# Selective scan on one core: one scan instruction over two states in the blocks that start from zero, z projected late through x's PSUM bank, and a reordered opening

## The chip, the cores and the metric

One core of one Trainium2 chip runs the whole program in one launch. The metric is device time in microseconds (us), lower is better; a time is the median of several runs. The engines are PE (TensorE), DVE (VectorE), ACT (ScalarE), POOL (GpSimd) and SP (SyncE, which issues the DMAs). Each executes its own instructions in program order and waits on semaphores.

## The reference, cut to what matters

The program is two layers over 2 sequences of 1024 tokens, D = 512: causal attention with 32 heads and a masked dense layer, then a selective state-space layer and a mixture of low-rank experts. The change lies in the state-space layer:

```python
x, z = split(h @ in_proj_w)                       # DIN = 1024 each
x = silu(causal_conv4(x, conv_w, conv_b))
dt, Bm, Cm = split(x @ x_proj_w.T)                # R = 32, N = 16, N = 16, each rmsnorm'ed
dt = softplus(dt @ dt_proj_w.T + dt_bias)
def step(h, inp):                                 # h: [B, 1024, 16], zero at token 0
    x_t, dt_t, B_t, C_t = inp
    dA = exp(dt_t[..., None] * A)                 # A = -exp(A_log)
    h = dA * h + dt_t[..., None] * B_t[:, None, :] * x_t[..., None]
    return h, einsum('bdn,bn->bd', h, C_t)
y = (scan(step) + x * D) * silu(z)
```

## The kernel before, in words

The token stream is cut into NB = 4 blocks of 512 tokens, k = 0 to 3. Blocks 0 and 2 begin a sequence, so their scans start from zero; blocks 1 and 3 go on from a kept state. In a block, channels lie on partitions: MT = 8 tiles, m = 0 to 7, of 128 channels. A tile has NS = 16 states n. T = 8k + m counts tiles. In every tile, for each n:

- ACT writes the decay `exp(dt * A[n])` (128x512) to a PSUM bank (L1764, "da" below). Three banks are used in turn, `DA_SLOT`.
- DVE writes `u * B[n]` for two states at once to `dbx`, a ring of RING = 4 buffers (`drive`, L2036); for n in `POOL_DRIVES` = 4, 5, 12, 13 POOL does it, one state at a time (L1860).
- DVE runs the recurrence over the 512 tokens as one scan instruction (L2062) into `hs`, a ring of 4. In blocks 0 and 2 its initial value is the constant 0.0, in 1 and 3 a column of `state`, which ACT keeps from the block before (L1726).
- POOL multiplies by C: `hc = hs * C[n]` (L1872), ring of HC_RING = 8; it follows each `hc` of n = 0, 1, 8, 9 with the drive of n + 4, and the `hc` of n = 11 with the next tile's `u = dt * x` (`take_u`, L1851).
- PE adds the 16 `hc` in a PSUM bank with an identity matmul (L1496).

Beside that, a tile carries the next block's x (PE L1360, ACT copies, three DVE convolution taps L1923, silu on ACT L1597), this block's z (PE L1376, silu L1592), the softplus of the next tile's dt (PE L1406, ACT L1644 to L1648, DVE `steps` L1931) and the gate of the tile before (DVE L1939), which ends one tile and is used below to mark tiles. ACT copies u to PSUM at n = 15, ahead of the da of n = 15 (`copy_u`, L1655). Each engine's order is written out by hand in its `turn`. For k below 3 ACT's two silus of a tile, with their two table loads, stand at its n = 14; PE's z stands at n = 3 to 6 and has a PSUM bank of its own.

These waits matter below. A scan of state n needs its da, its `dbx` (`s.dbx` or, from POOL, `s.dbp`), and `hc` of state n - 4 done, since it writes over that buffer of `hs`. A drive needs the scan of its slot's former user. POOL's `hc` needs the scan's semaphore `s.h`, which is raised when the scan instruction ends.

The opening, ahead of block 0, takes 16 token tiles through two layer norms (DVE L2085, L2093, L2108 and statistics), transposes them, and makes the first block's x, convolution, B, C and dt. It goes through the steps in a fixed pattern, one token tile and one step at a time, and ends with a chain through all engines to the first drive.

## Time and profile before

| | us |
|---|---|
| median of 3 runs | 2193.57 (2190.50 to 2195.39) |
| the profiled execution, its own time | 2186.21 |
| its span in the trace | 2184.4 |
| opening, first token tile on DVE to first drive | 927.5 to 1023.7 |
| block 0, first drive to block 1's | 1023.7 to 1263.2 |
| block 1 | 1263.2 to 1506.8 |
| block 2 | 1506.8 to 1745.8 |
| block 3 and the tail | 1745.8 to 2184.4 |

| busy over the span | us | share |
|---|---|---|
| PE | 1906.2 | 87% |
| DVE | 1682.3 | 77% |
| ACT | 1237.9 | 57% |
| POOL | 988.6 | 45% |

The shares are means over stages with different limits. In a timeline row, the first number is the start, the second the time from the first instruction's start to the last one's end, xN the count, and the brackets hold the idle time before it and what ended it. Instructions of one engine overlap a little at their ends, so the distance between starts (the pitch) is what an instruction costs, not its duration.

### The profile page before, as it was taken

What the parts mean: (1) busy time and instruction counts of PE and PEld (TensorE: products, weight loads), DVE (VectorE), ACT (ScalarE), POOL (GpSimd) and SP (SyncE); (2) the same over time, 40 slices, a digit from 0 to 9 for tenths busy, and PEclk for the clock granted to TensorE, in tenths of its full rate; (3) what the DMA queues carried; (4) which work ended last, traced back from release to release, by engine and by line L of the source; (5) the groups of instructions that cost most, each with busy time, mean ns of one, the idle gap of its engine ahead of it and who ended that gap; (6) DMA issues with size and microseconds to landing.
All of it is one profiled execution on the core that took longest, in us unless ns stands there. A gap on an engine that the chain in (4) does not pass through costs nothing. (4 is left out here: it accounts for less than half of the span.)

```text
span 2184.4 us, 28918 instructions
## 1 busy us (share of the span) xinstructions
PE 1906.2 (87%) x7500; PEld 813.9 (37%) x7500; DVE 1682.3 (77%) x2483; ACT 1237.9 (57%) x2576; POOL 988.6 (45%) x775
## 2 busy tenths in 40 slices
PE   5899999999999879847988888888888888888895
PEld 2344444344444335423333333333333333333442
DVE  6678578567776337596999999998999889899542
ACT  2266665555665722146667656665767656666453
POOL 1000000000000011132999889998999887777321
PEclk9799999999999989978999999999999999999998
DMA  7254253341542232024101040005000341110400
GB/s 188 52 86 86 49 93 72 62 85 38 86 75 62 78 121 70 10 77 183 53 21 30 23 186 29 24 24 222 26 28 24 114 148 34 49 39 30 130 25 20
DMA packets 105513, 155.70 MB, mean 71 GB/s; under 512 B 15182, under 2 KB 69198, under 8 KB 101151
## 3 DMA queue, kind: packets, MB, share of 16 engines
q1 hardware_dynamic: 105375, 154.08, 26.2%
q8 instruction: 60, 0.98, 0.2%
q14 instruction: 78, 0.64, 0.1%
HBM read 119.47 MB, written 34.08 MB: 70 GB/s over the span
## 5 line engine op out<-in xcount | busy, mean ns | idle before, releaser
L1872 POOL TENSOR_TENSOR hc<-hs,work 128x512 f32<-128x512 f32 x512 | 672.4, 1332 | 137.2 <-DVE hs L2062 124.8
L1496 PE MATMUL ps<-hc,identity 128*128 128x512 f32 x1024 | 544.4, 636 | 94.3 <-POOL hc L1872 87.7
L1764 ACT ACTIVATE ps<-dts,na 128x512 f32<-128x512 f32 x512 | 346.2, 683 | 181.2 <-DVE hs L2062 179.3
L531 ACT ACTIVATE probs<-ps 128x512 f32<-128x512 f32 (+1 forms) x608 | 316.6, 577 | 222.8 <-PE ps L421 134.5
L1496 PEld LDWEIGHTS ps<-hc,identity 128*128 128x128 f32 x1024 | 185.7, 197 | 416.2 <-POOL hc L1872 260.6
L2062 DVE TENSOR_TENSOR_SCAN hs<-ps,state,dbx 128x512 f32<-128x512 f32 x256 | 318.2, 1270 | 16.4 <-ACT ps L1764 13.9
L2062 DVE TENSOR_TENSOR_SCAN hs<-ps,dbx 128x512 f32<-128x512 f32 x256 | 304.4, 1210 | 15.9 <-ACT ps L1764 7.5
L721 POOL TENSOR_TENSOR t_sin<-q_swap,cos_sin 128x512 f32<-128x512 f32 x32 | 41.6, 1301 | 601.0 <-DVE q_swap L608 601.0
L645 DVE TENSOR_REDUCE mx<-ps 128x1 f32<-128x512 f32 (+3 forms) x432 | 271.4, 666 | 35.7 <-PE ps L385 19.7
L2036 DVE TENSOR_TENSOR dbx<-ps,work 128x1024 f32<-128x1024 f32 x192 | 231.0, 1203 | 12.0 <-ACT ps L1655 12.0
L385 PE MATMUL ps<-k,q 96*128 96x512 bf16 (+3 forms) x768 | 228.5, 337 | 8.9 <-DVE mx L645 5.3
L645 DVE TENSOR_REDUCE nm<-ps 128x1 f32<-128x384 f32 (+3 forms) x176 | 105.9, 640 | 157.7 <-PE ps L388 156.4
L418 PE MATMUL ps<-q,k 99*128 99x512 bf16 (+3 forms) x768 | 211.3, 328 | 16.5 <-ACT probs L531 5.2
L352 PE MATMUL ps<-tokens,weights 128*128 128x512 f32 (+1 forms) x384 | 202.8, 621 | 10.3 <-ACT q_raw L483 6.5
L432 PE MATMUL ps<-probs,va 128*32 128x512 f32 (+3 forms) x1536 | 159.1, 497 | 5.4 <-ACT probs L531 4.9
L1860 POOL TENSOR_TENSOR dbx<-u_sb,work 128x512 f32<-128x512 f32 x128 | 162.8, 1272 | 1.3 <-issue 1.3
L385 PEld LDWEIGHTS ps<-k,q 96*128 96x128 bf16 x768 | 74.5, 98 | 166.3 <-DVE mx L645 92.2
L1376 PE MATMUL ps<-tokens,weights 128*128 128x512 f32 x256 | 131.6, 596 | 0.0
L891 POOL TENSOR_TENSOR work<-x_sb,up 128x512 f32<-128x512 f32 x16 | 20.2, 1265 | 236.7 <-DVE up L924 236.7
L1360 PE MATMUL ps<-tokens,weights 128*128 128x512 f32 x256 | 121.7, 621 | 5.6 <-DVE dts L1931 2.9
L418 PEld LDWEIGHTS ps<-q,k 99*128 99x128 bf16 x768 | 72.9, 98 | 117.4 <-ACT probs L531 63.4
L388 PE MATMUL ps<-mask_b,ident_b 128*128 128x128 bf16 x512 | 101.8, 225 | 1.1 <-issue 1.1
(201 smaller groups left out, 2479.4 us busy)
## 6 DMA issues: line engine op xcount, KB each, us to landing
work<-bc_d SPq DMA_DIRECT2D x32, 1024.0 KB, 14.6
weights<-in_w_in SPq DMA_DIRECT2D x64, 256.0 KB, 2.7
split_parts<-parts SPq DMA_DIRECT2D x32, 384.0 KB, 5.1
k<-split_parts SPq DMA_DIRECT2D x96, 128.0 KB, 4.5
q<-split_parts SPq DMA_DIRECT2D x96, 128.0 KB, 4.4
y_d<-yo SPq DMA_DIRECT2D x32, 256.0 KB, 2.1
weights<-in_w_qkv SPq DMA_DIRECT2D x8, 768.0 KB, 4.7
probs<-in_L_attn_x SPq DMA_DIRECT2D x4, 1024.0 KB, 12.2
```

The source lines that it names most:

```text
L352: mm = pe.matmul(pr_ps, w3[:, par, w, k, :], xnT[:, k, tokens(base, tb)], start=(k == 0), stop=(k == KC - 1))
L385: mm = pe.matmul(bank[:, y * w:y * w + w], q6[0:QK, head, i * P:i * P + P], k6[0:QK, head, BLK * p:BLK * p + w], start=True, stop=not diag)
L418: mm = pe.matmul(slot[:, y * w:y * w + w], k6[:, head, j * P:j * P + P], q6[:, head, hi - w:hi], start=True, stop=not diag)
L432: mm = pe.matmul(o_ps[VW * h:VW * h + VW, lo:hi], va[:, j, VW * h:VW * h + VW], probs[:, j % 2, h, lo:hi], start=(j == 0), stop=(n in COPY ...
L531: act.activation(probs[:, j % 2, h:h + heads, hi - w:hi], st_ps[u % SLOTS][:, 0:heads * w].rearrange("p (x n) -> p x n", x=heads), ACT.Exp ...
L645: dve.tensor_reduce(out, bank[:, 0:heads * w].rearrange("p (x n) -> p x n", x=heads), AX.X, ALU.max, negate=True).then_inc(a.max_rd, 1)
L1496: pe.matmul(ps[:, PY, :], keep.ident[:], hc[:, n % HC_RING, :], start=False, stop=(n == NS - 1)).then_inc(s.ys, 1)
L1764: act.activation(ps[:, PDA + DA_SLOT[n], :], dts[:, par, :], ACT.Exp, scale=col(na, m, n)).then_inc(s.da, 1)
L1860: pool.tensor_tensor(dbx[:, n % RING, :], u_sb[:], bcb[:, n, :], ALU.mult).then_inc(s.dbp, 1)
L1872: pool.tensor_tensor(hc[:, n % HC_RING, :], hs[:, n % RING, :], bcb[:, NS + n, :], ALU.mult).then_inc(s.hc, 1)
L2036: dve.tensor_tensor(dbx[:, n % RING:n % RING + 2, :], u.unsqueeze(1).broadcast_to([P, 2, BLK]), bcb[:, n:n + 2, :], ALU.mult).then_inc(s.d ...
L2062: dve.tensor_tensor_scan(hs[:, n % RING, :], ps[:, PDA + DA_SLOT[n], :], dbx[:, n % RING, :], 0.0 if zero_start else col(state, m, n), ALU ...
```

## The change

- In blocks 0 and 2 (`in_pairs`), DVE scans states n - 1 and n in one instruction over 1024 columns, at odd n. The decay of the first token of the odd state is a zero column in PSUM, so the recurrence begins anew there: ACT writes columns 1 to 511 of odd states only, and two memsets ahead of each such block set the column. `s.h` rises by 2 when the long scan ends.
- For k below 3 the da has four PSUM banks, n % 4 (`da_home`). The fourth is z's: z now goes through x's bank PX at n = 9 to 12 (`Z_LATE`), after the softplus has been read from it, and PE's next x waits for the silu of z.
- ACT's silus of tile T move from its n = 14 to n = 2 of tile T + 1, the gate on DVE from n = 2 to n = 3, `count_x` on PE from n = 15 to n = 8 of the next tile (the last tile of a block excepted).
- The opening does its first four token tiles as a block with rings of 4, then follows a written order `OPENING`; two more convolution buffers are borrowed, and the tail steps stand between the last token tiles. The B and C loads of block 0 wait for the pieces they overwrite, not for all.
- Three tiles of each block, not one, are unrolled ahead of the loop.

```diff
-PY, PU, PDA, PXP, PX, PZ = 0, 1, 2, 5, 6, 7
+PY, PU, PDA, PXP, PX, PZ = 0, 1, 2, 7, 6, 5
+OPENING = "sxxsxssxsxsxssxsxsxssxsxsxsssxsqxrxxdxx"
+FIRST_BACK = (3, 4, 3)
...
+        def start(first_block, x2_tile, step, more):
+            first_block()
+            walk(OPENING, {"x": lambda n: x2_tile(TB + n), "s": lambda n: step(*divmod(n, 4)), **more})
...
+def in_pairs(k):
+    return k % SPB == 0 and k < LAST
+def da_home(k, n):
+    return DA_SLOT[n] if k == LAST else n % RING
+def da_back(k, m, n):
+    if k < LAST:
+        return RING
+    return FIRST_BACK[n] if m == 0 and n < len(FIRST_BACK) else DA_BACK[n]
...
 # DVE
+                def scan(k, m, n):
+                    T = k * MT + m
+                    dve.wait_ge(s.da, T * NS + n + 1)
+                    if n in POOL_DRIVES:
+                        dve.wait_ge(s.dbp, T * NPD + pool_drives(n + 1))
+                    else:
+                        dve.wait_ge(s.dbx, T * (NS - NPD) + drives(n + 1))
+                    if n >= RING or from_on(T, 1):
+                        dve.wait_ge(s.hc, T * NS + n + 1 - RING)
...
+                    states = 2 if in_pairs(k) else 1
+                    h, home = (n + 1 - states) % RING, PDA + da_home(k, n + 1 - states)
...
+                    dve.tensor_tensor_scan(row(hs, h), row(ps, home), row(dbx, h),
+                                           0.0 if k % SPB == 0 else col(state, m, n), ALU.mult, ALU.add).then_inc(s.h, states)
+                def zero_column(n):
+                    dve.memset(ps[:, PDA + n % RING, 0:1], 0.0).then_inc(s.zero, 1)
...
+                            if n % 2 or not in_pairs(k):
+                                scan(k, m, n)
+                        if last and n % RING % 2 and n >= NS - RING and k + 1 < LAST and in_pairs(k + 1):
+                            dve.wait_ge(s.h, T * NS + n + 1)
+                            zero_column(n)
...
-                        if scans and n == (3 if k == LAST else 2) and from_on(T, 1):
+                        if scans and n == 3 and from_on(T, 1):
                             gate(T - 1, 1 - par)
 # ACT
-                        if n == (10 if last else 14):
+                        if not first and n == 2:
+                            silus(k, m - 1, 1 - par)
...
+                        if last and px and n == 10:
                             silus(k, m, par)
...
                         if scans and not last and n == NS - 1:
                             copy_u(T + 1)
...
+                            back = da_back(k, m, n)
+                            if n >= back or from_on(T, 1):
+                                act.wait_ge(s.h, T * NS + n + 1 - back)
+                            since = n % 2 if in_pairs(k) else 0
...
+                            act.activation(ps[:, PDA + da_home(k, n), since:BLK], dts[:, par, since:BLK], ACT.Exp,
                                            scale=col(na, m, n)).then_inc(s.da, 1)
 # PE
+                            if from_on(T, 1):
+                                pe.wait_ge(s.zs, T)
...
-                        c = n - (Z_LATE if k == LAST else KC - 1)
+                        c = n - (KC - 1 if last and px else Z_LATE)
                         if pz and 0 <= c < KC:
                             project_z(k, m, par, c)
...
+                        else:
+                            pe.wait_ge(s.dts, T + 2)
+                    mm = pe.matmul(ps[:, PX, :], wzr[:, par, c, :], xnT[:, c, k * BLK:(k + 1) * BLK],
...
 # SP
+                        if j == 0:
+                            if i % 2:
+                                sp.wait_ge(i1.up, n + ROWS_AT_ONCE)
+                            else:
+                                sp.wait_ge(x2_store[n // ROWS_AT_ONCE], 16)
+                                sp.wait_ge(i1.xn, n + ROWS_AT_ONCE)
```

The code of POOL's `turn` is not changed.

How the order moves on DVE: one unrolled tile of block 0, from gate to gate. `dbx<-ps` is a drive, `hs<-ps,dbx` a scan, `acc` a tap, `dts` the steps, `yo` the gate. Before:

```order
L1939 TENSOR_TENSOR yo<-ps,sz 128x512
L2062 SCALAR_TENSOR_TENSOR hs<-ps,dbx 128x512 x2
L2036 TENSOR_TENSOR dbx<-ps,work 128x1024
L2062 SCALAR_TENSOR_TENSOR hs<-ps,dbx 128x512 x2
L2036 TENSOR_TENSOR dbx<-ps,work 128x1024
L2062 SCALAR_TENSOR_TENSOR hs<-ps,dbx 128x512
L1923 SCALAR_TENSOR_TENSOR acc<-pad,cw,acc 128x512
L2062 SCALAR_TENSOR_TENSOR hs<-ps,dbx 128x512
```

Now, from the same gate to the scan of the last four states:

```order
L1997 TENSOR_TENSOR yo<-ps,sz 128x512
L2094 TENSOR_TENSOR dbx<-ps,work 128x1024
L2116 SCALAR_TENSOR_TENSOR hs<-ps,dbx 128x1024
L2094 TENSOR_TENSOR dbx<-ps,work 128x1024
L2116 SCALAR_TENSOR_TENSOR hs<-ps,dbx 128x1024
L1981 SCALAR_TENSOR_TENSOR acc<-pad,cw,acc 128x512 x2
L2094 TENSOR_TENSOR dbx<-ps,work 128x1024
L2116 SCALAR_TENSOR_TENSOR hs<-ps,dbx 128x1024
L1981 SCALAR_TENSOR_TENSOR acc<-pad,cw,acc 128x512
L1989 SCALAR_TENSOR_TENSOR dts<-ps,keep_rows 128x512
L2116 SCALAR_TENSOR_TENSOR hs<-ps,dbx 128x1024
L2094 TENSOR_TENSOR dbx<-ps,work 128x1024
```

Two scans have become one, each drive stands between two long scans, and the first two taps follow each other directly; behind the last row come the long scans of states 12, 13 and of 14, 15, one after the other.

How the order moves on ACT: the end of a tile of block 0 and the start of the next. `ps<-dts,na` is a da, `ps<-u_sb` the copy of u, `state` the kept state; the rows with a table load and its silus are `silus`. Before:

```order
L1597 ACT_TABLE_LOAD
L1597 ACTIVATE xc<-acc 128x512
L1592 ACTIVATE sz<-ps 128x512
L1628 ACT_TABLE_LOAD
L1764 ACTIVATE ps<-dts,na 128x512
L1726 ACTIVATE state<-hs 128x1
L1655 ACTIVATE ps<-u_sb 128x512
L1764 ACTIVATE ps<-dts,na 128x512
```

Now:

```order
L1684 ACTIVATE ps<-u_sb 128x512
L1796 ACTIVATE ps<-dts,na 128x511
L1755 ACTIVATE state<-hs 128x1
L1796 ACTIVATE ps<-dts,na 128x512
L1755 ACTIVATE state<-hs 128x1
L1796 ACTIVATE ps<-dts,na 128x511
L1755 ACTIVATE state<-hs 128x1
L1627 ACT_TABLE_LOAD
L1627 ACTIVATE xc<-acc 128x512
L1622 ACTIVATE sz<-ps 128x512
L1656 ACT_TABLE_LOAD
```

The silus have moved behind the copy of u, the da of n = 15 and the next tile's first two da; the copy of u still stands ahead of the da of n = 15.

## Rows read from the trace of the kernel before

**Rows 1.** Busy time by stretch: us, then busy (x instructions) of PE, PEld, DVE, ACT, POOL
```profile
1300.00:1400.00 100.00, 88.73 (x188) 33.55 (x188) 98.14 (x96) 61.41 (x102) 91.87 (x72) 0.98 0.09 29
```

**Rows 2.** The page's costliest groups: busy, mean ns, idle before and its releaser
```profile
L1872 POOL TENSOR_TENSOR hc<-hs,work 128x512 f32<-128x512 f32 x512 | 672.4, 1332 | 137.2 <-DVE hs L2062 124.8
...
L2062 DVE TENSOR_TENSOR_SCAN hs<-ps,dbx 128x512 f32<-128x512 f32 x256 | 304.4, 1210 | 15.9 <-ACT ps L1764 7.5
```

**Rows 3.** Timeline of DVE, a tile of block 0, gate to gate
```profile
1117.26 0.67 DVE L1939 TENSOR_TENSOR yo<-ps,sz 128x512 f32<-128x512 f32 x1
...
1140.21 1.20 DVE L2036 TENSOR_TENSOR dbx<-ps,work 128x1024 f32<-128x1024 f32 x1
1141.60 1.22 DVE L2062 TENSOR_TENSOR_SCAN hs<-ps,dbx 128x512 f32<-128x512 f32 x1 [0.19 <-DVE dbx L2036]
1142.73 1.20 DVE L2036 TENSOR_TENSOR dbx<-ps,work 128x1024 f32<-128x1024 f32 x1
1143.85 2.33 DVE L2062 TENSOR_TENSOR_SCAN hs<-ps,dbx 128x512 f32<-128x512 f32 x2
1146.10 0.67 DVE L1939 TENSOR_TENSOR yo<-ps,sz 128x512 f32<-128x512 f32 x1
1146.68 2.33 DVE L2062 TENSOR_TENSOR_SCAN hs<-ps,dbx 128x512 f32<-128x512 f32 x2
1148.92 1.20 DVE L2036 TENSOR_TENSOR dbx<-ps,work 128x1024 f32<-128x1024 f32 x1
1150.04 2.33 DVE L2062 TENSOR_TENSOR_SCAN hs<-ps,dbx 128x512 f32<-128x512 f32 x2
```

**Rows 4.** Timeline of POOL, the same tile and the start of the next
```profile
1129.30 1.27 POOL L1860 TENSOR_TENSOR dbx<-u_sb,work 128x512 f32<-128x512 f32 x1
1130.54 1.70 POOL L1872 TENSOR_TENSOR hc<-hs,work 128x512 f32<-128x512 f32 x1
...
1135.88 1.27 POOL L1851 TENSOR_TENSOR u_sb<-dts,xc 128x512 f32<-128x512 f32 x1
1137.11 4.96 POOL L1872 TENSOR_TENSOR hc<-hs,work 128x512 f32<-128x512 f32 x4
1142.98 1.27 POOL L1872 TENSOR_TENSOR hc<-hs,work 128x512 f32<-128x512 f32 x1 [0.91 <-DVE hs L2062]
1144.21 1.27 POOL L1860 TENSOR_TENSOR dbx<-u_sb,work 128x512 f32<-128x512 f32 x1
...
1146.67 1.27 POOL L1860 TENSOR_TENSOR dbx<-u_sb,work 128x512 f32<-128x512 f32 x1
```

**Rows 5.** Timeline of ACT, the end of that tile
```profile
1133.21 1.28 ACT L1597 ACT_TABLE_LOAD   x1
...
1136.94 0.69 ACT L1764 ACTIVATE ps<-dts,na 128x512 f32<-128x512 f32 x1
...
1137.66 0.58 ACT L1655 ACTIVATE ps<-u_sb 128x512 f32<-128x512 f32 x1
1138.18 0.67 ACT L1764 ACTIVATE ps<-dts,na 128x512 f32<-128x512 f32 x1
```

**Rows 6.** Timeline of DVE, the end of the opening and the first tile
```profile
1004.83 4.79 DVE L1923 SCALAR_TENSOR_TENSOR acc<-pad,cw,acc 128x512 f32<-128x512 f32 x6 [3.91 <-ACT pad L1582]
...
1023.67 1.23 DVE L2036 TENSOR_TENSOR dbx<-ps,work 128x1024 f32<-128x1024 f32 x1 [2.12 <-ACT ps L1655]
...
1027.25 4.56 DVE L2062 TENSOR_TENSOR_SCAN hs<-ps,dbx 128x512 f32<-128x512 f32 x4
```

**Rows 7.** Timeline of DVE, a wait in block 1, and two gates of block 2
```profile
1378.85 2.54 DVE L2062 TENSOR_TENSOR_SCAN hs<-ps,state,dbx 128x512 f32<-128x512 f32 x2 [0.30 <-ACT ps L1764]
...
1570.53 0.67 DVE L1939 TENSOR_TENSOR yo<-ps,sz 128x512 f32<-128x512 f32 x1
...
1599.47 0.67 DVE L1939 TENSOR_TENSOR yo<-ps,sz 128x512 f32<-128x512 f32 x1
```

**Rows 8.** Timelines of POOL and DVE, the end of block 0
```profile
1261.21 1.27 POOL L1851 TENSOR_TENSOR u_sb<-dts,xc 128x512 f32<-128x512 f32 x1
...
1263.20 1.22 DVE L2036 TENSOR_TENSOR dbx<-ps,work 128x1024 f32<-128x1024 f32 x1 [3.29 <-ACT ps L1655]
```

More of the change, by code:

```diff
@@ L1069, in scan_stage, with soft_of @@
         dts = sb("dts", [P, 2, BLK])
-        soft = keep.rows
+        def soft_of(first):
+            return sz if first else keep.rows
         wxr = room[:, 0:2 * KC * P].rearrange("p (a c n) -> p a c n", a=2, n=P)
@@ L1162, in turns @@
                 return
-            apart = 3 if k == 0 else 1
+            apart = 3
             for m in range(apart):
@@ L1169, in turns, with pad_of, acc_of @@
             turn(k, MT - 1, 1)
-        def start(x2_tile, step):
-            for i in range(TB + X2_LAG + 2 * MT + 1):
-                x2_tile(i)
-                j = i - TB - X2_LAG + 1
-                if j >= 0:
-                    step(*divmod(j, 4))
+        def start(first_block, x2_tile, step, more):
+            first_block()
+            walk(OPENING, {"x": lambda n: x2_tile(TB + n), "s": lambda n: step(*divmod(n, 4)), **more})
+        def pad_of(k, m, par):
+            if k < 0 and m // 2 % 2:
+                return hc[:, 2 * par:2 * par + 2, :].rearrange("p a n -> p (a n)")[:, 0:BLK + CONV - 1]
+            return pad[:, par, :]
+        def acc_of(k, m, par):
+            return (yo if k < 0 and m // 2 % 2 else acc)[:, par, :]
         def x_bank(m):
@@ L1320, in _ @@
                 load(-1, 1, 1)
-                start(x2_tile, early)
-                load(0, 0, 0)
+                start(first_block, x2_tile, early, {"r": lambda n: load(0, 0, 0)})
                 broadcast(0)
@@ L1510, in turn @@
                             step_sizes(T + 1, 1 - par, False, px)
-                        if px and n == (9 if last else NS - 1):
-                            if first:
+                        if px and n == 8 and not first:
+                            if isinstance(m, int) and m == 1:
                                 pe.wait_ge(s.dt_in, k + 1)
                                 pe.wait_ge(s.bc_sb, k + 1)
+                            count_x(k, m - 1, 1 - par)
+                        if last and px and n == 9:
                             count_x(k, m, par)
@@ L1546, in early @@
                             project_x(-1, 2 * p + phase, phase, c, x_bank(phase))
-                    if p and phase == 1:
-                        for m in (2 * p - 2, 2 * p - 1):
-                            count_x(-1, m, m % 2)
-                start(x2_tile, early)
-                mean_square(-1)
-                step_sizes(0, 0, True, True)
+                    counted = p - 2 if p < MT // 2 and phase == 1 else p - 2 + phase if p == MT // 2 and phase < 2 else -1
+                    if counted >= 0:
+                        for i in range(2):
+                            count_x(-1, 2 * counted + i, i)
+                start(first_block, x2_tile, early, {"q": lambda n: mean_square(-1), "d": lambda n: step_sizes(0, 0, True, True)})
                 pe.wait_ge(i1.ev, T2)
@@ L1624, in silus @@
                         silu_x(k, m, par)
[L1625 to L1628 removed]
+                    silu_z(k, T)
+                    act.preload_act_table_set("natural_log_exp_and_others")
                 def select(q, m, par):
@@ L1883, in turn, with add_up, first_block @@
                         take_u(T + 1, 0, 0)
+                def add_up(t):
+                    pool.wait_ge(i1.up, t + 1)
+                    pool.tensor_tensor(x2[:, t, :], x2[:, t, :], up[:, t % RING, :], ALU.add).then_inc(i1.x2, 1)
+                def first_block():
+                    for t in range(TB):
+                        add_up(t)
                 def x2_tile(i):
-                    t = i - 1
-                    if 0 <= t < T2:
-                        pool.wait_ge(i1.up, t + 1)
-                        pool.tensor_tensor(x2[:, t, :], x2[:, t, :], up[:, t % 2, :], ALU.add).then_inc(i1.x2, 1)
+                    if TB <= i - 1 < T2:
+                        add_up(i - 1)
                 pool.memset(dtT[RK:RK + 1, :], 1.0).then_inc(r.dt_ones, 1)
@@ L1894, in _ @@
                 pool.wait_ge(r.dt_ones, 2)
-                start(x2_tile, lambda p, phase: None)
-                take_u(0, 0, 0)
+                start(first_block, x2_tile, lambda p, phase: None, {"d": lambda n: take_u(0, 0, 0)})
                 for k in range(NB):
@@ new lines, in first_block @@
+                def first_block():
+                    for t in range(TB + 1):
+                        if t < TB:
+                            mask_rows(t)
+                            first_stats(t)
+                        if 1 <= t < TB:
+                            first_apply(t - 1)
+                    second_stats(0)
+                    first_apply(TB - 1)
+                    for t in range(1, TB):
+                        second_stats(t)
+                        second_apply(t - 1)
+                    second_apply(TB - 1)
@@ L2095, in x2_tile @@
[L2095 to L2109 removed]
+                        mask_rows(i)
```

253 lines of the change are left out of this document (132 added, 121 removed).

## The prediction

> **What bounds the kernel now.** I read the busy time by stretch first, to find the stage: inside the scan blocks DVE is busy 98% and POOL 92% [rows 1], while PE and ACT have room. So a tile costs what DVE's instructions cost, and POOL is close behind. The reader is to see both numbers, as a change that gives DVE 2% has little behind it before POOL is met. The costliest groups then say how the two engines stand to each other: POOL's 512 `hc` wait 125 us in all for scans, DVE's 256 scans from zero wait only 16 us [rows 2]. POOL follows DVE, and DVE never waits for POOL.
>
> Third, the timeline of one tile gives prices. From gate to gate it is 28.84 us [rows 3]; in block 2 it is 28.94 [rows 7]. Starts tell what an instruction costs: a drive over 1024 columns 1.12, a gate over 512 columns 0.58 [rows 3], a scan over 512 columns (4.56 - 1.22) / 3 = 1.11 [rows 3, 6]. On POOL an operation costs (4.96 - 1.27) / 3 = 1.23, and 1.66 where a tap runs beside it (1.70 in place of 1.27) [rows 4].
>
> The same rows show why DVE never waits for POOL. Scan 0 ends at 1142.82, POOL starts `hc` 0 0.16 later and ends drive 5, the fourth operation from there, at 1147.94 [rows 3, 4]. The scan that needs it, of state 5, starts at 1150.04 [rows 3]: 2.1 us of slack. That slack is made of scans 1 to 4, which run while POOL works.
>
> **The change, part by part.**
>
> *The long scan itself.* The second 512 columns of a drive cost 1.12 - 0.58 = 0.54, so the fixed part of a DVE instruction is some 0.04, and a long scan costs 2 x 1.11 - 0.04 = 2.18. The trace has no scan over 1024 columns. Bounds: nothing saved, 2.22; or all of the difference between a scan and a gate is fixed, 2.22 - 0.53 = 1.69. I take 2.18, as the drive is the nearest row. Eight of them save 0.3 us of DVE a tile. The Trainium skill (VectorE: DVE Perf Modes, the section on the TRN2 errata) says that an SBUF operand costs a fixed latency per instruction, so that a large tile pays once, and puts it at about 151 cycles; an estimate from that page is 0.16 saved by each merge, 1.2 us a tile. By that page the cycle below would be some 0.6 shorter, and the time some 8 us less.
>
> *What the long scan takes away.* `s.h` now rises when two states are done. POOL's order is not changed, so `hc` 0, drive 4, `hc` 1, drive 5 begin only at the end of scan 0/1, and scan 4/5 needs drive 5. Between them DVE has scan 2/3, the gate and one drive: 3.9 us. POOL needs 0.16 + 3 x 1.23 + 1.27 = 5.1. DVE waits 1.2 or more here, where it had slack. The same holds for scan 8/9, drives 12 and 13, and scan 12/13.
>
> A longer wait follows at the tile's end. Scan 14/15 needs the da of n = 15, and ACT has the copy of u ahead of that da; the copy needs `take_u`, which POOL runs after `hc` 11. From the end of scan 8/9 to there POOL has seven operations: `hc` 8, drive 12, `hc` 9, drive 13, `hc` 10, `hc` 11, `take_u`.
>
> So there is a closed chain from one scan 8/9 to the next, and its length is the new tile:
>
> 1. POOL, seven operations: 0.16 + 1.66 (a tap runs beside `hc` 8) + 5 x 1.23 + 1.27 = 9.2 [rows 3, 4].
> 2. ACT, copy of u 0.52 and da 0.67 [rows 5], hand-offs 0.14 (from the end of `take_u` to the next drive 0.72 [rows 8], of which the copy is 0.58): 1.3.
> 3. DVE, scan 14/15, two drives, scan 0/1 to its end: 2.18 + 2.24 + 2.27 = 6.7.
> 4. POOL, `hc` 0, drive 4, `hc` 1, drive 5: 5.1.
> 5. DVE, scan 4/5 2.27, 0.19 because the drive behind it waits for that very scan (as scan 0 now waits for its drive [rows 3]), drive 1.12, scan 6/7 2.18, two taps in a row 1.5 (six took 4.79 [rows 6]), drive 1.12, scan 8/9 2.27: 10.7.
>
> The sum is 33.0 us against 28.84, so 4.1 more a tile. It stands on 14 tiles, m = 0 to 6 of blocks 0 and 2: **+57 us**. By a scan of 1.69 it would be five times 0.5 less, 30.6: still more than now.
>
> *The last tile of blocks 0 and 2.* There the end chain is another: after scan 14/15 POOL has two `hc` where it had one before `take_u`, 1.2 more ahead of DVE's first drive, which already waits 3.29 [rows 8]. That is the lower bound. PE's `count_x` stands behind the add of state 8, which the long scan makes available a scan and an `hc` later; if this is not covered, the chain of norms behind it moves by 2.27 + 1.23 as well: 4.7. I take 3 for each, **+6**.
>
> *Four da banks, silus at n = 2, gate at n = 3, z through PX.* In block 1 the scans stay single. The 0.30 that a scan waits for ACT [rows 7] should go, as ACT may run one da further ahead and has no silus at n = 14 (3.7 us from table load to the next da [rows 5]). At n = 2 those 3.7 us lie behind the next tile's first two da, while DVE has its last scan, two drives and two scans to do, about 5.7, so they are covered, narrowly. Bounds 0 and -0.6 a tile, and I take -0.3 on seven tiles: **-2**. In blocks 0 and 2 they lie beside the waits above. z on PE waits for DVE's `steps`, and behind it are the adds from state 9 on; their `hc` come later than the steps, so nothing is lost, and if it were, the ring of 8 `hc` would give POOL some 10 us. SP's weight loads and stores keep their order; the store of y waits for a gate one scan later, and nothing waits for that store within a tile. Block 3 has three da banks and the same order as before: 0.
>
> *The opening.* After the last tap, which ends at 1009.62, the chain to the first drive takes 14.05 us [rows 6], in which DVE is nearly idle. The new order moves the steps of the last token tiles behind the last tap and starts the first projection earlier, but it also gives ACT two rounds of silus and table loads in a row (3.7 us or more each [rows 5]) before the last `count_x`. The bounds are 0 and -14 (the whole chain filled with work). With one more round of ACT in the chain and the rest filled, 14 less 2 x 3.7 and the norms and steps that DVE has in it anyway (some 2), I take **-5**: the first drive near 1019. The B and C loads start when the norms are written, earlier by the same amount, so they stay hidden; without that cover the first tile waits for a landing.
>
> **Sum.** 57 + 6 - 2 - 5 = +56 on the profiled execution's own 2186.2, so 2242. The median of the runs stands 7.4 above that execution, and with it the forecast is **2249 us**.
>
> **Rivals.**
>
> - *DVE's sum sets the tile* (faster). If POOL's drives and u were ready in time, a tile would be 6 x 1.12 + 8 x 2.18 + 2.2 + 1.2 = 27.5, some 27.8 with one wait: 1.05 less on 16 tiles, -17, with -2 and -5 it gives 2169. For it: DVE is the busiest engine, and DVE's waits for POOL are none today. Against it: it needs POOL's four operations in under 3.9 us, one in under 0.95, and no row has one below 1.23. Chance 0.07. The Trainium skill's fixed latency (the same section) would take off 14 us more, an estimate of 2155.
> - *A smaller loss.* The long scan is as cheap as 1.69, or the copy of u is not the last link and only the waits at scans 4/5 and 12/13 stand; both give about 30.6 a tile. 14 x 1.7 + 3 - 7 = +20, so 2213. For it: the scan's fixed part is not seen directly. Chance 0.10.
> - *A larger loss.* ACT's silus at n = 2 come late, as they now queue behind the delayed da of n = 15, and da 2 and 3 hold up scan 2/3. By the rows da 3 is ready just when scan 2/3 could start, and that place has 1.2 us to spare before drive 5 arrives; beyond that each us costs 14. At 2 us past it, 2277. Chance 0.08.
> - *Nothing to be measured.* The opening would have to give back 57. Chance 0.03.
>
> **Numbers.** The forecast has 0.72. Its own range is 2232 to 2266. The range that I give, 2213 to 2270, takes in the smaller loss and the upper bounds of the last tiles and of the opening; it leaves out the faster case, most of the larger loss, and no change. A difference of 0.2% (4.4 us) is about what a measurement of this kernel can tell from none. Faster by more than that 0.07, within it 0.03, slower 0.90.
>
> **What the new profile would show.** Gates of blocks 0 and 2 some 33 us apart; long scans of 2.2 to 2.3 us; DVE idle ahead of the scans of 4/5 and 12/13 with POOL's `dbx` as releaser, and ahead of 14/15 with ACT's da; POOL's share in these blocks down from 92% to near 83%. Block 1 near 29.3 a tile, block 3 as it was, the first drive near 1019. The forecast is wrong if gates in block 0 stand 29 us or less apart, if DVE waits at other places, or if the opening moves by far more than 5.

## The result and the profile after

The changed kernel takes 2271.45 us (median of 4 runs, 2268.21 to 2272.08) where the kernel before takes 2192.75 (4 runs beside them): a ratio of 1.0364, 95% interval 1.0350 to 1.0377. It is slower, and 1.45 us beyond the top of the range that was given. The profiled execution has a span of 2266.4, 82.0 more than before.

The costliest groups of the changed kernel's page, in the columns of [rows 2]:

```profile
L1924 POOL TENSOR_TENSOR hc<-hs,work 128x512 f32<-128x512 f32 x512 | 672.0, 1328 | 225.4 <-DVE hs L2116 207.0
...
L2116 DVE TENSOR_TENSOR_SCAN hs<-ps,dbx 128x1024 f32<-128x1024 f32 x128 | 292.0, 2283 | 81.0 <-ACT ps L1796 34.8
```

POOL's `hc` do the same work as before (672 us), but stand idle 88.2 us longer (225.4 against 137.2), nearly all of it for scans; the whole program got 82.0 longer. The 128 long scans are themselves a little cheaper than the 256 they replace (292.0 against 304.4 busy), but now wait 81.0 where those waited 15.9.

Busy time by stretch, in the columns of [rows 1]; first a tile of block 0 from gate to gate, then 100 us of block 1, where no scan is merged:

```profile
1162.82:1196.98 34.16, 27.42 (x54) 9.79 (x54) 28.81 (x20) 20.23 (x47) 27.20 (x22) 0.95 0.08 24
...
1339.00:1439.00 100.00, 88.02 (x186) 34.38 (x186) 99.37 (x97) 61.41 (x102) 93.12 (x72) 0.97 0.10 29
```

A tile of 34.16 holds 28.81 of DVE and 27.20 of POOL. Neither engine is full any more: each waits for the other, DVE in part by way of ACT. In block 1 DVE is now 99% busy, and the wait for ACT of [rows 7] is gone.

From here on lengths are compared, not clock times, since the stage ahead of the opening ends some 5 us earlier or later from one execution to the next. The timelines of one tile of block 0 show the closed chain, from one scan 8/9 to the next. DVE:

```profile
1139.57 2.27 DVE L2116 TENSOR_TENSOR_SCAN hs<-ps,dbx 128x1024 f32<-128x1024 f32 x1
1141.77 0.72 DVE L1981 SCALAR_TENSOR_TENSOR acc<-pad,cw,acc 128x512 f32<-128x512 f32 x1
...
1147.38 2.29 DVE L2116 TENSOR_TENSOR_SCAN hs<-ps,dbx 128x1024 f32<-128x1024 f32 x1 [0.76 <-POOL dbx L1912]
1152.57 2.29 DVE L2116 TENSOR_TENSOR_SCAN hs<-ps,dbx 128x1024 f32<-128x1024 f32 x1 [2.91 <-ACT state L1755]
1154.78 2.33 DVE L2094 TENSOR_TENSOR dbx<-ps,work 128x1024 f32<-128x1024 f32 x2
1157.03 2.28 DVE L2116 TENSOR_TENSOR_SCAN hs<-ps,dbx 128x1024 f32<-128x1024 f32 x1
1160.61 2.29 DVE L2116 TENSOR_TENSOR_SCAN hs<-ps,dbx 128x1024 f32<-128x1024 f32 x1 [1.30 <-ACT state L1755]
1162.82 0.67 DVE L1997 TENSOR_TENSOR yo<-ps,sz 128x512 f32<-128x512 f32 x1
1163.40 1.22 DVE L2094 TENSOR_TENSOR dbx<-ps,work 128x1024 f32<-128x1024 f32 x1
1164.53 2.28 DVE L2116 TENSOR_TENSOR_SCAN hs<-ps,dbx 128x1024 f32<-128x1024 f32 x1
...
1168.06 2.28 DVE L2116 TENSOR_TENSOR_SCAN hs<-ps,dbx 128x1024 f32<-128x1024 f32 x1
1170.25 0.73 DVE L1981 SCALAR_TENSOR_TENSOR acc<-pad,cw,acc 128x512 f32<-128x512 f32 x1
1171.13 1.53 DVE L1981 SCALAR_TENSOR_TENSOR acc<-pad,cw,acc 128x512 f32<-128x512 f32 x1 [0.15 <-DVE acc L1981]
...
1173.71 2.27 DVE L2116 TENSOR_TENSOR_SCAN hs<-ps,dbx 128x1024 f32<-128x1024 f32 x1
```

POOL in the same tile:

```profile
1141.92 1.69 POOL L1924 TENSOR_TENSOR hc<-hs,work 128x512 f32<-128x512 f32 x1 [2.28 <-DVE hs L2116]
...
1149.70 1.26 POOL L1903 TENSOR_TENSOR u_sb<-dts,xc 128x512 f32<-128x512 f32 x1
...
1159.47 1.27 POOL L1924 TENSOR_TENSOR hc<-hs,work 128x512 f32<-128x512 f32 x1 [2.03 <-DVE hs L2116]
...
1163.14 1.28 POOL L1912 TENSOR_TENSOR dbx<-u_sb,work 128x512 f32<-128x512 f32 x1
...
1170.49 3.29 POOL L1924 TENSOR_TENSOR hc<-hs,work 128x512 f32<-128x512 f32 x2 [1.02 <-DVE hs L2116]
```

And ACT:

```profile
1151.08 0.60 ACT L1684 ACTIVATE ps<-u_sb 128x512 f32<-128x512 f32 x1 [4.74 <-POOL u_sb L1903]
1151.62 0.67 ACT L1796 ACTIVATE ps<-dts,na 128x511 f32<-128x511 f32 x1
```

Read along it: scan 8/9 ends at 1141.84, POOL's seven operations end with u at 1150.96, ACT copies u and only then makes the da of n = 15, scan 14/15 starts at 1152.57 after 2.91 us of waiting, scan 0/1 ends at 1159.31, POOL's drive 5 ends at 1164.42, scan 4/5 starts at 1164.53, the next scan 8/9 at 1173.71.

At scan 4/5 two paths arrive together. The scan starts 1.13 after the drive ahead of it on DVE (1163.40), which is a drive's own pitch, and 0.11 after POOL's drive 5. So the trace doesn't tell whether POOL's drive 5 or DVE's own row of work behind the 1.30 wait for ACT at scan 2/3 sets this place.

The 82.0 us by place, from gate to gate: 14 tiles of blocks 0 and 2, the first of them from the first drive, together +74.6 (5.3 each; 34.15 in the steady tiles against 28.84), their last tiles +7.4 and +6.9, block 1 and what lies behind block 2 together -2.2, the opening -4.7 (it begins at 927.42, against 927.49 before), with its first drive here:

```profile
1018.96 2.36 DVE L2094 TENSOR_TENSOR dbx<-ps,work 128x1024 f32<-128x1024 f32 x2 [2.08 <-issue]
```

The last tile of block 0 (44.14 us against 36.71), rows of DVE, ACT and PE:

```profile
1283.99 2.29 DVE L2116 TENSOR_TENSOR_SCAN hs<-ps,dbx 128x1024 f32<-128x1024 f32 x1 [4.67 <-ACT ps L1796]
1286.60 0.74 DVE L2084 SCALAR_TENSOR_TENSOR bcT<-ps,nw,keep_rows 32x512 f32<-32x512 f32 x1 [0.32 <-ACT keep_rows L1646]
...
1294.49 0.69 DVE L1989 SCALAR_TENSOR_TENSOR dts<-ps,keep_rows 128x512 f32<-128x512 f32 x1 [3.04 <-ACT keep_rows L1677]
...
1301.92 1.22 DVE L2094 TENSOR_TENSOR dbx<-ps,work 128x1024 f32<-128x1024 f32 x1 [4.50 <-ACT ps L1684]
...
1282.74 0.59 ACT L1639 ACTIVATE keep_rows<-ps 64x512 f32<-64x512 f32 x1 [2.11 <-PE ps L1409]
1283.23 0.67 ACT L1796 ACTIVATE ps<-dts,na 128x511 f32<-128x511 f32 x1
...
1287.68 3.51 PE L1519 MATMUL ps<-hc,identity 128*128 128x512 f32 x4 [2.40 <-POOL hc L1924]
1291.12 1.25 PE L1429 MATMUL ps<-dtT,dtm_w 33*128 33x512 f32 x2
```

ACT's squares (L1639) wait for PE's `count_x` (L1409), and the da of n = 11, behind them, holds up scan 10/11 for 4.67 us. The products of that scan come late, their sums occupy PE from 1287.68 to 1291.19, and the step matmul (L1429), behind them, starts only at 1291.12. Block 1's first drive then waits 4.50, 1.2 more than in [rows 8]. PE's mean granted clock, as a share of 2.4 GHz, is 0.92 in this tile against 0.91 before, but 0.84 in block 2's last tile against 0.90, so the +6.9 there may hold some of the clock's cost.

### The profile page after: what moved, and what is told of

Read it like the earlier page. It is cut to its first block and busy times, and to the rows that moved or that the text cites. A ratio compares the mean times of both kernels' runs of the same rounds, so it can differ in the third digit from the quotient of the medians.

```text
span 2266.4 us, 27914 instructions
## 1 busy us (share of the span) xinstructions
PE 1927.1 (85%) x7500; PEld 815.4 (36%) x7500; DVE 1693.0 (75%) x2359; ACT 1234.1 (54%) x2576; POOL 988.4 (44%) x775
## 5 line engine op out<-in xcount | busy, mean ns | idle before, releaser
L1924 POOL TENSOR_TENSOR hc<-hs,work 128x512 f32<-128x512 f32 x512 | 672.0, 1328 | 225.4 <-DVE hs L2116 207.0
L1796 ACT ACTIVATE ps<-dts,na 128x512 f32<-128x512 f32 (+1 forms) x512 | 341.9, 680 | 68.2 <-DVE hs L2116 67.2
L2116 DVE TENSOR_TENSOR_SCAN hs<-ps,dbx 128x1024 f32<-128x1024 f32 x128 | 292.0, 2283 | 81.0 <-ACT ps L1796 34.8
L1399 PE MATMUL ps<-tokens,weights 128*128 128x512 f32 x256 | 141.9, 638 | 17.0 <-DVE dts L1989 17.0
L1755 ACT ACTIVATE state<-hs 128x1 f32<-128x1 f32 (+1 forms) x256 | 49.6, 194 | 139.1 <-DVE hs L2116 139.0
L1380 PE MATMUL ps<-tokens,weights 128*128 128x512 f32 x256 | 118.2, 608 | 2.6 <-DVE dts L1989 1.9
```

The costliest lines, as they stand in the source:

```text
L1796: act.activation(ps[:, PDA + da_home(k, n), since:BLK], dts[:, par, since:BLK], ACT.Exp, scale=col(na, m, n)).then_inc(s.da, 1)
L1924: pool.tensor_tensor(hc[:, n % HC_RING, :], hs[:, n % RING, :], bcb[:, NS + n, :], ALU.mult).then_inc(s.hc, 1)
L2116: dve.tensor_tensor_scan(row(hs, h), row(ps, home), row(dbx, h), 0.0 if k % SPB == 0 else col(state, m, n), ALU.mult, ALU.add).then_inc(s. ...
```

## The experiments

Each edit is against the changed kernel. "Tile" is the distance of two gates in the steady tiles of block 0. The kernel before was timed beside each group of runs.

**Merge undone, everything else kept.**

```diff
 def in_pairs(k):
-    return k % SPB == 0 and k < LAST
+    return False
```

(and the opening's two `zero_column` calls are dropped)

> Every scan is of 512 columns again; the earlier opening, z through the bank PX, the taps at steps 7 to 9 and the silus at step 2 stay. Theory A (the loss comes from the long scan's late signal in a closed chain with GpSimd and ScalarE): the tiles of blocks 0 and 2 fall from 34.15 us to 28.3 to 29.0, first drive still near 1019, profiled span near 2172 to 2178, so 0.99 to 0.995 of the kernel before. Rival B (z through x's bank and the later silus cost the time): the tiles stay above 32 us and the span above 2230. Rival C (taps in consecutive steps beside GpSimd): tiles of 0.8 us above 28.84, the span near that of before.

Measured: 2175.06 us (6 runs), ratio to the kernel before 0.9943, interval 0.9931 to 0.9955; span 2168.3, tiles 28.60. This is the fastest version here, 0.6% faster than the kernel before. (Its span lies below the 2172 to 2178 expected because the opening began 5.3 us earlier in that execution than in the changed kernel's.) So without the merge z through x's bank, the moved silus and gate, four da banks and the opening cost nothing, and the whole loss comes with the merge: rivals B and C fall as accounts of it. Its tile, in the columns of [rows 1]:

```profile
1164.26:1192.85 28.59, 25.28 (x53) 10.35 (x54) 28.12 (x28) 20.13 (x48) 27.23 (x22) 0.94 0.09 28
```

POOL has 27.23 us of work in 28.59 and stands idle for 1.36. As long as its work stays, whatever it idles beyond that lengthens the tile by as much.

**Two scans back to back in place of the long one**, first with one signal behind the second, then with a signal of each:

```diff
+                    if states == 2:
+                        for i in range(2):
+                            one = dve.tensor_tensor_scan(hs[:, h + i, :], ps[:, home + i, :], dbx[:, h + i, :],
+                                                         0.0, ALU.mult, ALU.add)
+                        one.then_inc(s.h, 2)          # second kernel: .then_inc(s.h, 1) on each
+                        return
```

> In the pair blocks two scans of 512 columns stand back to back where the long one stood, and only the second raises the semaphore, by two. Theory A (only the moment of the signal matters): the tile stays at 34.0 to 34.4 us, span within 5 us of the changed kernel's 2266. Rival D (the long instruction itself is dear, by its second bank or its width): the tile falls by the difference of two short scans (2 x 1.13) from the long one's 2.19 pitch, or by more, and the sign tells which.

> As the run beside it, but each of the two scans raises the semaphore by one at its own end; both still start behind both decays and both drives. Theory A: GpSimd's first product starts about 1.1 us sooner at each of the two places of the chain (after scan 0 and after scan 8), so the tile falls to about 32.0 us and the span by about 30 us to 2235. Rival B or C: no change, 2266 within 5 us.

Measured: with one signal 2269.62 us and tiles of 34.25, with two 2233.44 us and tiles of 32.28. The same scans at the same place: 2.0 us a tile hang on the moment of the signal alone. The instruction's length is not the cause. Two short scans take 2.25 from start to start of what follows, here in the first kernel's timeline of DVE, the long one 2.19: a merge saves 0.06 us of DVE (0.04 at the scans 14/15).

```profile
1168.49 2.33 DVE L2118 TENSOR_TENSOR_SCAN hs<-ps,dbx 128x512 f32<-128x512 f32 x2
1170.74 0.73 DVE L1981 SCALAR_TENSOR_TENSOR acc<-pad,cw,acc 128x512 f32<-128x512 f32 x1
```

A signal of each state still leaves the tile 3.7 us above single scans. That part comes with the order: both scans of a pair stand where the second one stood, behind both da and behind what was between them (a drive ahead of 0/1, a tap and a drive ahead of 8/9), so even the first one comes late. POOL in the second kernel waits 2.07 ahead of product 0 and 2.89 ahead of product 8, where it waits 0.53 and 0.08 with single scans:

```profile
1150.64 1.28 POOL L1924 TENSOR_TENSOR hc<-hs,work 128x512 f32<-128x512 f32 x1 [2.07 <-DVE hs L2118]
...
1166.42 1.27 POOL L1924 TENSOR_TENSOR hc<-hs,work 128x512 f32<-128x512 f32 x1 [2.89 <-DVE hs L2118]
```

**The copy of u behind the da of n = 15.**

```diff
-                        if scans and not last and n == NS - 1:
-                            copy_u(T + 1)
...
                                 keep_state(T, m, n + 1 - RING)
+                        if scans and not last and n == NS - 1:
+                            copy_u(T + 1)
```

> ScalarE's copy of the next tile's u stands behind decay 15 instead of ahead of it; GpSimd's order and the long scans stay. Theory A: scan 14/15 no longer waits for GpSimd's u (2.9 us at each tile), its wait goes; then copy, decays 0 and 1 and the silus come later and scan 2/3 shows a wait of about 1.7 us; the tile falls to about 31.9 us, the span by about 32 us to 2234. Rival B (the silus and z): no change or a longer tile.

Measured: 2243.27 us, span 2241.4, tiles 32.09 (steps 31.8 to 32.2). The wait at scan 14/15 falls to 0.28, and scan 2/3 now waits 1.87, near the 1.7 expected (timeline of DVE):

```profile
1146.81 2.29 DVE L2116 TENSOR_TENSOR_SCAN hs<-ps,dbx 128x1024 f32<-128x1024 f32 x1 [0.28 <-POOL hc L1924]
...
1155.41 2.29 DVE L2116 TENSOR_TENSOR_SCAN hs<-ps,dbx 128x1024 f32<-128x1024 f32 x1 [1.87 <-ACT state L1755]
```

The span fell by 25 us for some 32 expected: a steady tile gave 2.05 for 2.25, the last tiles got 0.3 and 0.4 longer, and the opening began 2.7 later in this execution.

**No drives on POOL.**

```diff
-POOL_DRIVES = (4, 5, 12, 13)
+POOL_DRIVES = ()
```

(and the waits on `s.dbp` go)

> All drives run on VectorE, so GpSimd has four operations less per tile and VectorE two merges of two drives more (2.24 us). Theory A (GpSimd's run between scan 8/9 and u, and between scan 0/1 and its drives, sets the tile): blocks 0 and 2 get shorter although VectorE does more, 30.0 to 31.5 us for 34.15; the loop is shorter by hc8's run (two of seven operations, 2.5 us) and the scans 4/5 and 12/13 wait for nobody. Theory D (VectorE's own sum sets the tile): blocks 0 and 2 get longer by 2.2 us. In blocks 1 and 3, where no pairs are, the tile gets longer by 1 to 2.3 us in both.

Measured: 2288.65 us; tiles of blocks 0 and 2 33.14, of block 1 31.47. DVE's 2.2 us more show in block 1 (+2.2), while block 0 gets 1.0 shorter: the sign is theory A's, the size is not (30.0 to 31.5 expected). Timelines of DVE and POOL say why:

```profile
1154.87 2.29 DVE L2113 TENSOR_TENSOR_SCAN hs<-ps,dbx 128x1024 f32<-128x1024 f32 x1 [1.70 <-ACT ps L1794]
...
1149.73 2.51 POOL L1921 TENSOR_TENSOR hc<-hs,work 128x512 f32<-128x512 f32 x2 [1.65 <-DVE hs L2113]
```

POOL is now early, and waits for scan 10/11; u, its copy and the da of n = 15 follow from that scan, and DVE, with 30.98 us of work in the tile, has only this 1.70 left to lose. The bound had passed to DVE, which the expectation had not summed.

**Taps apart.**

```diff
+                        if px and in_pairs(k) and not last:
+                            if n in (7, 9, 11):
+                                tap(k, m, par, (n - 7) // 2)
-                        if px and at <= n < at + CONV - 1:
+                        elif px and at <= n < at + CONV - 1:
```

> In the pair blocks the three taps stand at steps 7, 9 and 11, one behind each long scan, in place of two in a row at 7 and 8. Theory C (two taps in a row cost 0.8 us, the second one took 1.53 us for 0.73, beside GpSimd): the tile falls by 0.7 to 0.9 us to 33.3, the span by 10 to 13 us to 2255. Else (the second tap is slow for GpSimd's work beside it, not for the tap ahead of it): a slow tap stays, at another place, and the tile falls by less than 0.3 us or moves by the tap that left the loop (0.64 us).

Measured: 2253.42 us, tiles 32.93, 1.22 less: more than either line expected. One whole tap left the chain (2.33 for two taps became 0.64 for one, -1.69), but the slow tap did not vanish. It now meets drive 13 on POOL, behind scan 10/11, and both are slow there (timelines of DVE and POOL):

```profile
1173.68 1.41 DVE L1981 SCALAR_TENSOR_TENSOR acc<-pad,cw,acc 128x512 f32<-128x512 f32 x1
...
1174.51 1.73 POOL L1912 TENSOR_TENSOR dbx<-u_sb,work 128x512 f32<-128x512 f32 x1
```

Drive 13 is in the chain and gives back 0.46: -1.69 + 0.46 = -1.23. So a tap is slow where it meets a POOL operation that is under way, and not for the tap ahead of it.

**u taken behind product 9.**

```diff
-                            if not last and n == 11:
+                            if not last and n == (9 if in_pairs(k) else 11):
                                 take_u(T + 1, m + 1, 1 - par)
```

> GpSimd takes the next tile's u behind product 9 instead of behind product 11, two operations (2.45 us) sooner. Theory A: decay 15, which stands behind the copy of u on ScalarE, comes 2.4 us sooner, the wait of scan 14/15 falls from 2.9 to about 0.5 us and the tile from 34.15 to 31.7 us; span near 2232. Rival B (silus and z): no change.

Measured: 2252.21 us, tiles 32.97, half of the expected gain. Scan 14/15 still waits (timeline of DVE):

```profile
1146.99 2.29 DVE L2116 TENSOR_TENSOR_SCAN hs<-ps,dbx 128x1024 f32<-128x1024 f32 x1 [1.73 <-POOL hc L1924]
```

The releaser is another. `hs` is a ring of four, so scan 14/15 overwrites states 10 and 11 and needs product 11, which u ahead of it has put back by one operation. My expectation had left out this second wait of the same scan.

**The last tile's squares behind the da of n = 11.**

```diff
-                        if last and px and n == 11:
+                        if last and px and n == (12 if in_pairs(k) else 11):
                             squares(k)
```

> In the last tile of blocks 0 and 2 ScalarE's squares stand behind decay 11, not ahead of it; all else as in the changed kernel. Theory E (of the last tile's extra 7 us some 2 come from decay 11 behind squares that wait for TensorE): the wait of scan 10/11 falls from 4.67 to about 2.5 us, products 10 and 11 and their sums on TensorE come 2 us sooner and with them the step matmul, so the last tile falls from 44.1 to about 42 us in both blocks; the other tiles stay at 34.15. Else (the roots and the normalization behind them end late anyway): the tile stays within 0.5 us of 44.1.

Measured: 2268.39 us; last tiles 42.78 and 42.39, so 1.4 and 2.3 less where 2 were expected, the other tiles as they were. The whole time hides it, as the opening began 3.9 later in this execution. How much of it the edit gave is not clear: in the changed kernel and in the runs on the one signal, the copy of u, the taps and u, where the squares keep their place, the last tiles range from 42.9 to 46.1, at mean granted clocks of 0.84 to 0.95 (0.96 and 0.91 here). Against these block 2 is clear of the scatter and block 0 is not. The waits are plainer: the one at scan 10/11 fell from 4.67 to 1.97, but the normalization behind it now waits 3.03 instead of 0.32, since the roots on ACT wait for PE all the same (timeline of DVE):

```profile
1287.08 2.29 DVE L2116 TENSOR_TENSOR_SCAN hs<-ps,dbx 128x1024 f32<-128x1024 f32 x1 [1.97 <-ACT ps L1796]
1292.40 0.74 DVE L2084 SCALAR_TENSOR_TENSOR bcT<-ps,nw,keep_rows 32x512 f32<-32x512 f32 x1 [3.03 <-ACT keep_rows L1646]
```

**Half of the merges, and three edits together.** In the first two kernels only some scans are long:

```diff
-                    states = 2 if in_pairs(k) else 1
+                    states = 2 if merged(k, n) else 1
...
-                            if n % 2 or not in_pairs(k):
+                            if n % 2 or not merged(k, n):
...
+def merged(k, n):
+    return in_pairs(k) and n // 2 % 2 == 1        # second kernel: == 0
```

The third keeps all merges and joins the edits on the copy of u, the taps and the squares.

> In blocks 0 and 2 only the scans 2/3, 6/7, 10/11 and 14/15 are one long instruction; 0, 1, 4, 5, 8, 9, 12 and 13 are single again. Theory A (a merge costs where GpSimd waits for the first of its two states, behind scans 0 and 8, and costs nothing where GpSimd is behind): half of the merges stay and nearly all of the loss goes, tiles of 28.4 to 30.0 us, ratio to the kernel before 0.99 to 1.003. Theory D (each long scan costs the same, the loss goes with their number): tiles near 31.4 us, ratio near 1.015.

> The other half: 0/1, 4/5, 8/9 and 12/13 are one long instruction, the rest single. Theory A: most of the loss stays; scan 14 no longer waits for decay 15, so some 1.1 us of the 2.9 us wait go, and up to 0.7 us of the wait at scan 2: tiles of 32.0 to 33.2 us, span 2235 to 2256. Theory D: tiles near 31.4 us, as in the run beside it.

> All pairs stay; the copy of u behind decay 15, the taps at steps 7, 9 and 11 and the last tile's squares behind decay 11, together. Theory A: the two savings of the closed chain (2.05 and 1.2 us) lie in different steps of it and add: tiles of 30.6 to 31.2 us, span near 2217 to 2222; still above single scans (28.60), as GpSimd's start behind scans 0/1 and 8/9 is the same. If another chain ends last: tiles of 31.5 us or more.

Measured: merges at 2/3, 6/7, 10/11 and 14/15 2233.41 us (5 runs), ratio 1.0191 (1.0171 to 1.0211), tiles 32.1; at 0/1, 4/5, 8/9 and 12/13 2251.65 us, tiles 33.1 to 33.6, at or above the top of the 32.0 to 33.2 expected; the three edits 2217.92 us, tiles 30.84 as the sum of their savings said. The first result is against theory A as it stood: it had priced these four merges at 1.4 us at most, and they cost 3.5. The other four cost 4.5 or more, where all eight cost 5.6: prices of merges don't add. POOL and DVE with the first four:

```profile
1164.68 4.62 POOL L1924 TENSOR_TENSOR hc<-hs,work 128x512 f32<-128x512 f32 x3 [2.24 <-DVE hs L2116]
...
1178.72 2.29 DVE L2116 TENSOR_TENSOR_SCAN hs<-ps,dbx 128x1024 f32<-128x1024 f32 x1 [2.71 <-ACT state L1755]
```

POOL stands idle 2.24 us ahead of product 6, for the end of scan 6/7, everything behind it on POOL is later by as much, and scan 14/15 pays 2.71 at the end of that row. So "POOL is behind there anyway" was wrong for 6/7. I formed theory F from it: POOL has no room in a tile, so a merge costs what POOL idles for it, place by place, and the run with single scans tells the price. In its timelines of DVE and POOL:

```profile
1171.58 0.73 DVE L1981 SCALAR_TENSOR_TENSOR acc<-pad,cw,acc 128x512 f32<-128x512 f32 x1
1172.22 1.22 DVE L2116 TENSOR_TENSOR_SCAN hs<-ps,dbx 128x512 f32<-128x512 f32 x1
...
1175.13 1.21 DVE L2116 TENSOR_TENSOR_SCAN hs<-ps,dbx 128x512 f32<-128x512 f32 x1
...
1164.82 6.18 POOL L1924 TENSOR_TENSOR hc<-hs,work 128x512 f32<-128x512 f32 x5
1171.74 3.48 POOL L1924 TENSOR_TENSOR hc<-hs,work 128x512 f32<-128x512 f32 x2 [0.74 <-DVE hs L2116]
```

Products 2 to 6 fill POOL until 1171.00, product 7 waits 0.74 for scan 7, which ends at 1171.66, and product 8 follows without a pause. Product 6, the last of the five, starts 1.9 us before scan 7 ends; scan 9 starts at 1175.13, behind a tap and a drive.

**Theory F at three places.** `merged` is true at 2/3, 4/5 and 12/13; at 8/9 alone; at 6/7 alone.

```diff
-    return in_pairs(k) and n // 2 % 2 == 1
+    return in_pairs(k) and n // 2 in (1, 2, 6)    # then: == 4, and == 3
```

> In blocks 0 and 2 only the scans 2/3, 4/5 and 12/13 are one long instruction. Theory F (GpSimd has 27.2 us of work in a tile that lasts 28.6 us with single scans; a merge costs as long as GpSimd stands idle for it, and that is read in the run with single scans from where GpSimd is when the first state ends): at these three places GpSimd starts its product behind the end of the second state anyway (0.6 us behind for 2/3, within 0.1 us for 12/13), so the tiles stay at 28.3 to 29.2 us and the ratio to the kernel before at 0.990 to 1.000. Theory D (each merge costs the same, 0.9 to 1.1 us as in the last two runs): tiles near 31.5 us, ratio near 1.015.

> Only scan 8/9 is one long instruction. Theory F: with single scans product 8 begins at once behind scan 8, and scan 9 ends 2.9 us behind that start, with a tap and a merge of drives between; merged, GpSimd stands idle for 2.8 to 3.7 us more (two taps now stand in a row ahead of it), so one merge alone makes the tile 31.4 to 32.4 us. Theory D: 29.5 to 29.7 us.

> Only scan 6/7 is one long instruction. Theory F: with single scans product 6 starts 1.9 us before scan 7 ends and product 7 then waits 0.74 us; merged, product 6 waits 1.9 us: GpSimd stands idle 1.1 us more, the tile is 29.4 to 30.0 us. The theory as it stood before the last runs (product 6 is behind anyway, a merge there is free): 28.4 to 28.8 us.

Measured: three merges 2193.90 us (12 runs), ratio 1.0011 (0.9998 to 1.0024), tiles 29.63; scan 8/9 alone 2229.15 us, tiles 32.0; scan 6/7 alone 2195.03 us, tiles 29.97. A like price for each merge is out: one costs 3.4, another 1.4, three others 1.0 together. 8/9 and 6/7 came out inside what theory F read from the run with single scans; POOL's wait for scan 8/9:

```profile
1166.26 1.69 POOL L1924 TENSOR_TENSOR hc<-hs,work 128x512 f32<-128x512 f32 x1 [3.96 <-DVE hs L2116]
```

The three merges missed it by 0.4, at 4/5, which I had taken as free without reading its place. There POOL idles too:

```profile
1152.44 7.18 POOL L1924 TENSOR_TENSOR hc<-hs,work 128x512 f32<-128x512 f32 x5 [1.41 <-DVE hs L2116]
```

The run with single scans would have told it: product 4, the third of the five from 1164.82, starts there at 1167.29, and scan 5 ends at 1168.30, so merged POOL waits 1.0 longer. The tile rose by 1.0. That agreement is partly a matter of what cancels: POOL also idles 0.33 and 0.43 ahead of products 2 and 12 in this run, and no longer the 0.74 and 0.53 ahead of products 7 and 0.

Tiles with POOL's work, its idle time (the tile less the work) and DVE's work, from the busy times of such tiles:

| kernel | tile | POOL busy | POOL idle | DVE busy |
|---|---|---|---|---|
| before | 28.84 | 27.24 | 1.60 | 28.12 |
| changed | 34.16 | 27.20 | 6.96 | 28.81 |
| all single | 28.59 | 27.23 | 1.36 | 28.12 |
| signal of each state | 32.27 | 26.83 | 5.44 | 29.44 |
| copy of u behind da | 32.09 | 27.30 | 4.79 | 28.81 |
| three edits | 30.83 | 27.27 | 3.56 | 28.51 |
| merges 2/3, 4/5, 12/13 | 29.61 | 27.31 | 2.30 | 28.50 |
| merge 8/9 | 32.01 | 26.77 | 5.24 | 28.98 |
| merge 6/7 | 29.98 | 27.23 | 2.75 | 28.18 |
| no drives on POOL | 33.14 | 22.42 | 10.72 | 30.98 |

As the idle time is a difference, the sum itself proves nothing. What the table shows is that POOL's work hardly moves (26.8 to 27.3) while the tile goes from 28.6 to 34.2. DVE's work moves little too (28.1 to 29.4), so the table alone doesn't single POOL out; theory F rests on the merges 8/9 and 6/7, priced ahead from POOL's place. Without the drives POOL has 4.8 us less, and DVE's 30.98 take its place as the bound.

## Why the prediction was wrong, point by point

The direction, the mechanism of the late signal and the place of DVE's longest new wait (scan 14/15) held. The second longest, at scan 2/3, stood in a rival and not in the forecast. The size did not hold: 2271 against 2249, and the sum against the profiled execution +82 against +56. Two terms of the sum failed above all, the two taps of step 5 and the last tiles. The kernel's median stands 3.2 above its profiled execution, not 7.4, which takes 4 of these 26 away again.

- *The long scan* (2.18): 2.19, from 1168.06 to 1170.25. The 0.04 for a merge was 0.04 to 0.06. An estimate from the 151 cycles of the Trainium skill (VectorE: DVE Perf Modes, the section on the TRN2 errata) was 0.16; the two scans back to back decide for the smaller number here.
- *Chain, steps 1, 3 and 4* (9.2, 6.7, 5.1): 9.12, 6.74 and 5.11. The length of step 4 is POOL's own; that it is what closes the chain is not shown, as DVE's path by way of scan 2/3 ends at the same place within 0.1.
- *Step 2* (1.3): 1.61, from u's end at 1150.96 to the scan at 1152.57. The scan starts 0.28 after the da ends; the hand-off was sized from rows in which ACT hands u, not a da, to DVE.
- *Step 5* (10.7): 11.56, from drive 5's end at 1164.42 to scan 8/9's end at 1175.98. This is the mis-sized term: "two taps in a row 1.5 (six took 4.79)". They took 2.33. The six were in the opening, where POOL does nothing; in the tile POOL starts products 6 and 7 just there, and both sides pay (1.53 for a tap of 0.73; 3.29 for two products of 2.49). The prediction had the meeting of a tap and a product in its rows, but priced it on POOL's side alone (1.66 for 1.23). The taps are 0.8 of the 1.1 by which the chain came out longer than forecast, step 2 is 0.3.
- The tile was so 34.15 and not 33.0. Against its own counterpart each of the 14 tiles lost 5.3, 74.6 in all, for 57 forecast: 17.6 of the miss.
- *The last tiles* ("I take 3 for each", bounds 1.2 and 4.7): +7.4 and +6.9, 8.3 of the miss. Even the upper bound was too low. It held the late `count_x`, but not that ACT's squares, which wait for it, stand ahead of the da of n = 11. With the squares behind that da these tiles are still 6.1 and 4.5 above the kernel before, so the cause of more than half of this term's miss (4.6 of 8.3) stays open.
- *Waits*: scans 12/13 and 14/15 wait where said, 0.76 (for 1.2 or more) and 2.91. Ahead of 4/5 no wait shows: scan 2/3 waits 1.30 for ACT first, and by the time the gate and drive 6 are through, POOL's drive 5 has ended (1164.42). The rival of a larger loss had this mechanism, and the room that the prediction gave that place took nearly all of it. So one of the prediction's own signs of being wrong, DVE waiting at other places, did show. No run moved the silus back with the merges kept, so what the 1.30 costs is not shown.
- *Silus, z, four banks, the opening* (-2 and -5): -2.2 and -4.7. The second is near the good end: the opening took 91.5 here, and 91.7 to 93.6 in the other runs that have it, against 96.2 before. POOL's share in these tiles is 80% (27.20 of 34.16), for 83%.
- The first paragraph had the cause in one sentence, DVE with 98% and POOL with 92% of the stage, and the sum followed one chain instead. The closed chain served for the fully merged kernel (the copy of u behind the da gave 2.05 of 2.25 expected, and its saving and that of the taps added), though u taken earlier gave half of what it said. For other sets of merges it missed: it took POOL as free wherever the chain did not pass.

Left open: whether any order of POOL makes the merge pay. Its whole gain is at most 0.06 x 8 = 0.5 us a tile, and the best version with all merges kept tiles of 30.84. Most of these kernels have one timed run each; their verdicts rest on tile lengths, which agree within 0.6 us among the steady tiles of a kernel, in most within 0.2.

## What to carry to other kernels

Merging two instructions delays the first one's signal by the second's whole time (2.0 us of a tile here), and moves the work that stood between them ahead of both (the other 3.7 come with it); read from the unmerged trace, place by place, when the consumer is free and when the second half ends. Where two engines that hand data to and fro are each over 90% busy, as POOL and DVE in a tile with single scans (27.23 and 28.12 of 28.59), there is little room for either to wait, whoever is called the bottleneck: beyond that room a wait lengthens the tile. And price an instruction from rows where the same neighbours run beside it.
